# A one-core graph kernel: the second norm stores its rows packed by run instead of scattering them, and the gated edges spread them with a one-hot product

## The chip, the cores and the metric

The kernel runs on one core of one Trainium2 chip. The metric is the device time of one execution in microseconds. The core has five engines that run side by side and wait for each other by semaphores: TensorE (PE, with its weight loads as PEld), VectorE (DVE), ScalarE (ACT), GpSimd (POOL) and SyncE (SP), which here only issues transfers. A name with a q behind it (SPq, PEldq) is that engine's instruction queue.

## The reference, cut to what matters

Four graph layers follow each other on 50000 nodes and 50000 edges, with 128 float32 values in a row. Edges are sorted by their destination `dst`. The two stretches in question compute the second normalisation and the edge half of the third layer:

```
x = x + L1(h)                                  # batch norm of the second layer, added to x
h = maximum(layernorm(x), 0)
proj_node = h @ W_node
proj_edge = proj_node[dst]                     # one row for each edge: its destination's
proj_radial = edge_attr_32 @ W_edge
m_node = segment_sum(proj_edge * proj_radial, src, nodes)
h_node = layernorm(concat(h @ W_center, m_node) @ W_concat)
```

As the edges are sorted by destination, all edges of one destination lie side by side; such a stretch is called a run. A destination without an edge has no run.

## The kernel before, in words

All lists are padded to 98 steps of 512 rows, four tiles of 128 rows each. Phases follow each other, with a barrier between them: prepare, mean_edges, mean_nodes, attention_edges, attention_nodes, feed_forward, second_norm_nodes, gated_edges, gated_nodes, relation_edges and last_sum_nodes. In the rows, names that begin with n_ belong to a phase over nodes and names that begin with e_ to a phase over edges; the line numbers tell the phases apart. Each phase is a software pipeline written by hand: an engine's body for index i does its piece of step i, then its pieces of steps i-1, i-2 and so on, in the order in which they are written. No planner moves anything.

**second_norm_nodes** (L1954 to L2103). For a step: SP loads `ut` (L1983) and `x1` (L1986). ACT scales `ut` into `vt` (L2018). PE turns it (L2052, four transposes). DVE adds `x1` (L2088) and takes the moments of each row (L265, L272). ACT takes the root (L280), DVE makes scale and shift (L290, L297), ACT applies them and the ReLU into `h2` (L304, four instructions). PE turns `h2` (L2069), ACT copies it (L2025), PE multiplies it by the fused centre weights (L2060), DVE copies the product into `own` (L2102) and SP stores it (L1990). Beside that, POOL scatters each row of `h2` into the table `at_first`, at the place of the first edge of that node's run (L702, four indirect transfers a step, with the places that DVE copies at L2092). Rows without an edge fall outside the table and are dropped.

**gated_edges** (L2106 to L2316). For a step of 512 edges: SP loads the rows of `at_first` (`hd`, L2143), which are zero except at the first edge of a run, a row `keep` that is 0 at such an edge and 1 elsewhere (L2147), the node indices (L2150), the edge features (L2153) and the keys (L2156). PE turns `hd` (L2287). DVE runs a scan over the 512 columns (L2216), which carries each first row over its whole run and over the border of a step. PE multiplies the result by `w_node` (L2280) and the edge features by `w_edge` (L2293); DVE multiplies both (L2189), compares keys (L2232) and finds the last edge of each source in a half step (L2198). PE sums messages with equal source (L2313) and multiplies (L2302). POOL adds the rows to two tables in memory (L713, four indirect transfers a step, two a table), and the pair for one table waits until the pair of the step before has landed.

**Two earlier phases already work in the manner of the changed kernel.** mean_edges stores its runs packed with one transfer a step, at a row that comes from a register, and each store waits for the one before (L753, L754); attention_edges does the same (L1155, L1156) and lets PE write at columns that come from registers (L1514, registers loaded at L191). mean_nodes builds a one-hot table on DVE (L1026) and loads four blocks a step at registers' rows (L928, registers loaded at L183).

Of the kernel before, what the change touches and what calls it, by code (L numbers as in the profile page):

```python
# [7 lines left out]
ALU = mybir.AluOpType  # L8
# [26 lines left out]
STEP_START, TILE_FIRST, STEP_LAST, NODE_START = 0, 1, TILES, TILES + 1  # L35
# [118 lines left out]
def col_values_of(scratch, i):  # L154

    return scratch["col_tab"].rearrange("s a c -> s (a c)")[bass.ds(i, 1), :]


def keep_values_of(scratch, i):

    return scratch["col_tab"].rearrange("s a c -> s (a c)")[bass.ds(i, 1), 0:ROWS].rearrange(
        "a c -> (a c)").partition_broadcast(P)
# [146 lines left out]
class Kept:  # L309


    def __init__(self, nc, ctx, size):
# [45 lines left out]
        self.starts = tile("starts", [1, size.steps, NODE_START + TILES], I32)  # L358
# [30 lines left out]
def prepare(nc, size, a, scratch, out, k, idx_placed, row_tab):  # L389

    S = size.steps
    with Phase(nc, "prep") as ph:
# [43 lines left out]
        starts_tab = ph.sb("starts_tab", [S, NODE_START + TILES], I32)  # L436
# [11 lines left out]
        col_tab = ph.sb("col_tab", [S, 2, ROWS], BF16)  # L448
# [118 lines left out]
        def _(dve):  # L567
# [74 lines left out]
            dve.tensor_scalar(starts_tab[:, STEP_START:STEP_START + 1], runs[:, 0:1], -1.0, None, ALU.add)  # L642
            for t in range(1, TILES):
                dve.tensor_tensor(starts_tab[:, TILE_FIRST + t - 1:TILE_FIRST + t], runs[:, t * P:t * P + 1], runs[:, 0:1],
                                  ALU.subtract)
# [12 lines left out]
            done(dve.reciprocal(inv_deg[:, :], inv_deg[:, :]))  # L658
            dve.sem_inc(lists_ready, 1)
# [9 lines left out]
            dve.tensor_copy(starts_tab[:, NODE_START:NODE_START + TILES], runs_ahead[:, :])  # L669
            dve.wait_ge(lists_turned, 1)  # L670
# [1283 lines left out]
def second_norm_nodes(nc, size, scratch, k, held):  # L1954
# [4 lines left out]
    with Phase(nc, "n3") as ph:  # L1959
# [5 lines left out]
        first_edge, first_edge_ready = ph.made("first_edge", [P, TILES], 4, I32)  # L1965
        scattered = ph.dma_sems("scattered")
        pool_turn = ph.sem("pool_turn")
# [6 lines left out]
        ps_v, ps_h, ps_o = ph.banks("v"), ph.banks("h"), ph.banks("o")  # L1974
        block = ph.ctx.enter_context(nc.Block())

        @block.sync
        def _(sp):
# [13 lines left out]
            each_step(body, S, 5)  # L1992
            for u in range(SLOTS):
                sp.wait_ge(own_out[u], all_moved(S, u))

        @block.gpsimd
        def _(pool):
            def body(i, u):
                j = i - 3
                if live(j, S):  # L2000
                    pool.wait_ge(first_edge_ready, j + 1)
                    pool.wait_ge(h2_ready, j + 1)
                    scatter(pool, scratch["at_first"], at(h2, u - 3), at(first_edge, u - 3), size.rows - 1,
                            at(scattered, u - 3), pool_turn, j)
            run_steps(pool, body, S, 3)
            for u in range(SLOTS):
                pool.wait_ge(scattered[u], all_moved(S, u, TILES))

        @block.scalar
        def _(act):  # L2010
            bn.scalar(act, k)

            def body(i, u):
# [13 lines left out]
                if live(j, S):  # L2027
# [5 lines left out]
                    if begun(j - 4):  # L2033
                        act.wait_ge(at(scattered, u - 2), moved(j - 4, u - 2, TILES))
# [4 lines left out]
            each_step(body, S, 3)  # L2039
# [5 lines left out]
        def _(pe):  # L2045
            def body(i, u):
# [8 lines left out]
                if live(j, S):  # L2055
# [6 lines left out]
                    ins.then_inc(own_done, 1)  # L2062
                j = i - 2
# [7 lines left out]
            run_steps(pe, body, S, 3)  # L2071

        @block.vector
        def _(dve):
            bn.vector(dve)

            def body(i, u):
# [3 lines left out]
                if live(j, S):  # L2081
# [8 lines left out]
                    if begun(j - 4):  # L2090
                        dve.wait_ge(at(scattered, u - 1), moved(j - 4, u - 1, TILES))
                    dve.tensor_copy(at(first_edge, u - 1)[:, :],  # L2092
                                    k.first_edges[:, bass.ds(j, 1), :].rearrange("p a t -> p (a t)")
                                    ).then_inc(first_edge_ready, 1)
                    dve.wait_ge(x2_ready, j + 1)
                    norm.moments_of(dve, home(x2, held, j), j, u - 1)
# [629 lines left out]
```

## Time and profile before

| what | value |
|---|---|
| median of three runs | 5418.84 us (5415.64 to 5418.9) |
| the profiled execution | 5410.56 us |
| its span in the trace | 5408.7 us |
| second_norm_nodes, first issue to the next phase's first issue | 2570.55 to 3095.66 us |
| gated_edges, first issue to the next phase's first issue | 3095.66 to 3870.58 us |

```profile
span 5408.7 us, 79229 instructions
PE 3836.6 (71%) x17844; PEld 2569.3 (48%) x17844; DVE 3830.6 (71%) x11946; ACT 1962.8 (36%) x4351; POOL 3041.4 (56%) x2764
POOL 4777557776766200000677678888401677777730
PEclk9999955557999999999777698998898999999965
```

The first line is the span. The second has for each engine its busy microseconds, their share of the span and the number of instructions. The last two cut the span into 40 slices of 135 us: a digit of POOL is its busy share in tenths, a digit of PEclk the clock granted to TensorE in tenths of 2.4 GHz. Slices 20 to 22 (counted from 1) hold the second norm, slices 23 to 29 the gated edges. The profiled execution is 8.3 us shorter than the median.

### The profile page before, as it was taken

Reading aid. Unit: us, or ns where it says so; the run is one execution under the profiler, and the core shown is the slowest. Engines: PE = TensorE matmul, PEld = TensorE weight load, DVE = VectorE, ACT = ScalarE, POOL = GpSimd, SP = SyncE. Lnnn points to the kernel's source line nnn. Section 1 sums busy time; section 2 is a strip of 40 time slices with the busy share of each in tenths; the row PEclk is TensorE's granted clock in tenths of the full one; section 3 lists DMA queues with packets and bytes.
Section 4 is the critical chain, followed back from the end, with each engine's and each line's share of the span. In section 5 each row is a group of like instructions: output and inputs, shape, how many; then the busy total and the mean of one; then the engine's idle time right before and its main releaser. Section 6 shows DMA issues by size and latency. Waiting matters only on the chain. (4 is left out here: it accounts for less than half of the span.)

```text
span 5408.7 us, 79229 instructions
## 1 busy us (share of the span) xinstructions
PE 3836.6 (71%) x17844; PEld 2569.3 (48%) x17844; DVE 3830.6 (71%) x11946; ACT 1962.8 (36%) x4351; POOL 3041.4 (56%) x2764
## 2 busy tenths in 40 slices
PE   2888843334899976899556588778564889888830
PEld 1666733332577765444445476667321434333310
DVE  4787788882778758666555466666597978888856
ACT  1565533331233322455655422222265333333300
POOL 4777557776766200000677678888401677777730
PEclk9999955557999999999777698998898999999965
DMA  8676677765666449766776577777697111111149
GB/s 297 156 163 159 142 225 224 217 201 152 184 190 189 127 137 312 240 209 201 230 219 213 181 143 129 130 131 131 153 345 257 32 33 38 41 43 44 45 168 371
DMA packets 867235, 919.54 MB, mean 170 GB/s; under 512 B 119255, under 2 KB 569575, under 8 KB 866911
## 3 DMA queue, kind: packets, MB, share of 16 engines
q1 hardware_dynamic: 497162, 524.59, 33.4%
q0 software_dynamic: 131904, 146.31, 13.5%
q10 hardware_dynamic: 237845, 245.19, 13.2%
q8 instruction: 98, 1.61, 0.1%
q14 instruction: 226, 1.85, 0.1%
HBM read 523.13 MB, written 426.76 MB: 176 GB/s over the span
## 5 line engine op out<-in xcount | busy, mean ns | idle before, releaser
L702 POOL DMA_INDIRECT at_first_table<-n_h,n_first_edge x784 | 801.9, 1023 | 1075.7 <-POOLq L701 891.4
L2568 PE MATMUL e_m<-e_by_rel,rel_w 128*128 128x512 f32 x1568 | 718.7, 613 | 0.0
L691 POOL DMA_INDIRECT e_xs<-x_table,e_idx x392 | 378.5, 966 | 421.7 <-POOLq L690 306.8
L691 POOL DMA_INDIRECT e_x<-x,idx_placed x392 | 441.4, 1126 | 149.3 <-issue 66.7
L2482 DVE SCALAR_TENSOR_TENSOR e_by_rel<-e_y,e_part_t 128x512 f32<-128x512 f32 x784 | 476.2, 680 | 32.3 <-PE e_y L2583 25.9
L691 POOL DMA_INDIRECT e_hs<-h_table,e_idx x392 | 396.0, 1010 | 179.0 <-POOLq L690 96.1
L702 POOL DMA_INDIRECT rel_sum_table<-e_res,scat_placed x392 | 397.6, 1014 | 148.4 <-POOLq L690 71.7
L2568 PEld LDWEIGHTS e_m<-e_by_rel,rel_w 128*128 128x128 f32 x1568 | 302.2, 198 | 346.5 <-issue 346.5
L961 PE MATMUL n_m<-n_mean,n_pick 128*128 128x129 f32 x784 | 204.7, 442 | 322.6 <-DVE n_pick L1026 322.6
L304 ACT ACTIVATE n_h<-n_x,n_norm_shift,n_norm_rstd 128x128 f32<-128x128 f32 x684 | 280.8, 482 | 310.7 <-issue 219.1
L280 ACT ACTIVATE e_norm_std<-e_norm_moments,eps 128x4 f32<-128x4 f32 x196 | 58.3, 297 | 911.8 <-DVE e_norm_moments L272 911.8
L713 POOL DMA_INDIRECT sum_table<-e_res,e_target x196 | 305.3, 1557 | 92.2 <-issue 56.1
L713 POOL DMA_INDIRECT sum_high_table<-e_res,e_target x196 | 313.1, 1598 | 65.2 <-issue 44.8
L961 PEld LDWEIGHTS n_m<-n_mean,n_pick 128*128 128x128 f32 x784 | 175.6, 329 | 351.6 <-DVE n_pick L1026 351.6
L888 PE MATMUL e_c<-e_res,e_pick 128*128 128x130 f32 x1960 | 252.8, 287 | 65.5 <-ACT e_packed L829 65.4
L888 PEld LDWEIGHTS e_c<-e_res,e_pick 128*128 128x128 f32 x1960 | 240.5, 200 | 74.5 <-issue 74.4
L2052 PE MATMUL n_v<-ident,n_vt 128*128 128x128 f32 x392 | 88.7, 367 | 191.4 <-ACT n_vt L2018 191.2
L2280 PE MATMUL e_p<-w_node,e_hdt 128*128 128x128 f32 x784 | 119.1, 299 | 131.8 <-DVE e_hdt L2216 131.6
L2313 PE MATMUL e_s<-e_same,e_msg 128*128 128x256 f32 x784 | 204.2, 408 | 0.0
L2255 ACT ACTIVATE e_gate<-e_g 128x512 f32<-128x512 f32 x98 | 58.5, 597 | 384.5 <-PE e_g L2293 373.8
L2360 PE MATMUL n_z<-n_low,ident 128*128 128x512 f32 x196 | 108.9, 638 | 121.2 <-ACT n_zn L304 82.3
L1804 PE MATMUL ff_m<-ff_hb,ff 128*128 128x512 f32 x392 | 186.2, 598 | 11.0 <-ACT ff_hb L1783 11.0
(396 smaller groups left out, 9632.9 us busy)
## 6 DMA issues: line engine op xcount, KB each, us to landing
x_table<-n_x ACTq DMA_DIRECT2D x244, 256.0 KB, 4.2
n_x<-x_table SPq DMA_DIRECT2D x244, 256.0 KB
mean_runs_table<-e_packed SPq DMA_DIRECT2D x98, 260.0 KB
n_mean<-mean_runs_table SPq DMA_DIRECT2D x392, 65.0 KB
at_first_table<-zero ACTq DMA_DIRECT2D x1, 25088.0 KB, 85.6
e_edge<-edge128T SPq DMA_DIRECT2D x98, 256.0 KB
e_keep<-col_tab_table SPq DMA_DIRECT2D x196, 128.0 KB
n_x<-x SPq DMA_DIRECT2D x98, 256.0 KB
```

Of the source, the lines that this page charges most:

```text
L304: last = act.activation(out[:, t, :], x[:, t, :], func, bias=at(self.shift, u)[:, t:t + 1], scale=at(self.rstd, u)[:, t:t + 1])
L691: pool.indirect_dma_start(out=tile[:, t, :], out_offset=None, in_=table, in_offset=bass.IndirectOffsetOnAxis(ap=idx[:, col + t:col + t + 1 ...
L702: pool.indirect_dma_start(out=table, out_offset=bass.IndirectOffsetOnAxis(ap=idx[:, t:t + 1], axis=0), in_=tile[:, t, :], in_offset=None, ...
L713: pool.indirect_dma_start(out=table, out_offset=bass.IndirectOffsetOnAxis(ap=idx[:, t:t + 1], axis=0), in_=tile[:, t, :], in_offset=None, ...
L888: ins = pe.matmul(ps_c[b // HALVES][:, b % HALVES, :], at(pick, u - 10)[:, pick_at[t] + b, :], at(res, u - 10)[:, t, :], start=(t == b), s ...
L961: ins = pe.matmul(at(ps_m, u - 1)[t // HALVES][:, t % HALVES, :], at(pick, u - 1)[:, t, :], at(mean, u - 1)[:, t, 0:D + 1], start=True, st ...
L1804: ins = pe.matmul(flat(at(ps_m[n], u)), k.ff1[:, n, :], flat(at(hb, u)), start=True, stop=True)
L2280: ins = pe.matmul(ps_p[:, t, :], at(hdt, u - 1)[:, t, :], k.w_node[:, :], start=True, stop=True)
L2313: ins = pe.matmul(flat(at(ps_s, u))[:, half], at(msg, u)[:, t, :], at(same, u - 2)[:, t, :], start=(t % 2 == 0), stop=(t % 2 == 1))
L2360: pe.matmul(flat(at(ps_z, u)), k.ident[:, :], flat(at(low, u)), start=True, stop=False)
L2482: ins = dve.scalar_tensor_tensor(at(by_rel, u - 5)[:, r, :], flat(ps_y), float(r), at(part_t, u - 5)[:, :], ALU.is_equal, ALU.mult)
L2568: ins = pe.matmul(flat(at(ps_m, u - 6)), k.rel_w[:, r, :], at(by_rel, u - 6)[:, r, :], start=(r == 0), stop=(r == RELS - 1))
```

## The change

The second norm no longer scatters. Each step of `h2` is multiplied on PE by a one-hot table `pick`, which moves the rows of nodes that have an edge to the front, in order, and drops the others. Each tile's product is written into one shared bank `c` at a column that comes from a register (how many runs begin in the step before that tile), so that the four tiles close up; what a tile writes behind its last row is written over by the next tile. DVE copies the bank into `packt`, PE multiplies it by `w_node`, ACT copies the product into `packed`, and SP stores the 512 rows with one transfer into the new table `proj_runs` at a row from a register. What lies behind the step's last real row is written over by the next step's store, so each store waits for the one before. Where each row goes within its tile is counted once ahead of the steps, by one product with a triangle of ones.

The gated edges load, for each tile of 128 edges, the 128 rows of `proj_runs` that begin at the tile's first run (four transfers, rows from registers). A list of slots (which of these rows an edge wants) is compared with the partition number, and PE multiplies this one-hot table `sel` by the rows. Transposes, scan, `keep` and the product with `w_node` are gone there. The small tables in prepare get one more row each.

```
 second_norm_nodes
-            scatter(pool, scratch["at_first"], at(h2, u - 3), at(first_edge, u - 3), ...)
+   SP   j = i - 6: begin = starts_of(nc, k, j, NODE_START, 1)[0]
+                   sp.wait_ge(packed_ready, j + 1)
+                   sp.wait_ge(placed, 16 * j)
+                   sp.dma_start(run_rows(scratch["proj_runs"], begin, TILES), packed).then_inc(placed, 16)
+   ACT  j = i - 5: act.wait_ge(proj_done, j + 1)
+                   act.activation(packed, ps_r, ACT.Copy)
+   PE   j = i - 3: firsts = (0,) + tuple(offsets_of(nc, k, j, NODE_FIRST, TILES - 1, PE_ENGINE))
+                   pe.wait_ge(pick_ready, j + 1)
+                   pe.wait_ge(packt_ready, j)
+                   pe.matmul(ps_c[:, bass.ds(firsts[t], P)], h2[:, t, :], pick[:, t, :])    # t = 0..3
+   PE   j = i - 4: pe.wait_ge(packt_ready, j + 1)
+                   pe.wait_ge(packed_ready, j)
+                   pe.matmul(ps_r[:, t, :], packt[:, t, :], k.w_node)                       # t = 0..3
+   DVE  j = i - 2: dve.tensor_tensor(pick, place_row, spread(slot), ALU.is_equal)
+   DVE  j = i - 4: dve.wait_ge(pack_done, j + 1)
+                   dve.tensor_copy(packt, ps_c)
-   DVE  j = i - 1: dve.tensor_copy(first_edge, k.first_edges)
 gated_edges
-   SP   hd <- in_order(at_first);  keep <- keep_values
+   SP   proj[:, t, :] <- proj_runs[bass.ds(begins[t], P), :]                                # t = 0..3
+   SP   slot <- slot_values
-   PE   pe.transpose(ps_t[:, t, :], hd[:, t, :])                                            # t = 0..3
-   DVE  dve.tensor_tensor_scan(hdt, keep, ps_t, before, ALU.mult, ALU.add)
+   DVE  dve.tensor_scalar(sel, slot, k.place[:, 0:1], None, ALU.is_equal)
-   PE   pe.matmul(ps_p[:, t, :], hdt[:, t, :], k.w_node)
+   PE   pe.matmul(ps_p[:, t, :], sel[:, t, :], proj[:, t, :])
 prepare
+   DVE  dve.tensor_scalar(starts_tab[:, EDGE_START:EDGE_START + TILES], runs[:, ::P], -1.0, None, ALU.add)
+   DVE  dve.tensor_copy(col_tab[:, 2, :], tile_slot)
+   DVE  dve.tensor_scalar(starts_tab[:, NODE_FIRST:NODE_FIRST + TILES - 1], runs_ahead[:, 1:TILES], runs_ahead[:, 0:1])
```

On PE, in the middle of the second norm, one step stands like this before (n_v is the turned `vt`, n_o the product for `own`, n_h the turned `h2`):

```order
2539 L2052 MATMUL n_v<-ident,n_vt 128x128 x4
2540 L2060 MATMUL n_o<-w_center_cat,n_h2t 128x128 x4
2541 L2069 MATMUL n_h<-ident,n_h 128x128 x4
2542 L2052 MATMUL n_v<-ident,n_vt 128x128 x4
```

At the same place of the changed kernel (n_c is the packed bank, n_r its product with `w_node`):

```order
3077 L2073 MATMUL n_v<-ident,n_vt 128x128 x4
3078 L2081 MATMUL n_o<-w_center_cat,n_h2t 128x128 x4
3079 L199 TENSOR_LOAD starts
3080 L2091 MATMUL n_c<-n_pick,n_h 128x128
3081 L2091 ISA
3082 L2091 MATMUL n_c<-n_pick,n_h 128x128
3083 L2091 ISA
3084 L2091 MATMUL n_c<-n_pick,n_h 128x128
3085 L2091 ISA
3086 L2091 MATMUL n_c<-n_pick,n_h 128x128
3087 L2100 MATMUL n_r<-w_node,n_packt 128x128 x4
```

Two groups of four products come between the product for `own` and the turning of `h2`, and a load of registers ahead of them.

On DVE, in the middle of the second norm, one step before:

```order
4470 L290 RECIPROCAL n_norm_rstd<-n_norm_std 128x4
4471 L297 SCALAR_TENSOR_TENSOR n_norm_shift<-n_norm_moments,n_norm_rstd 128x4
4472 L2088 TENSOR_TENSOR n_x<-n_v,n_x 128x512
4473 L2092 COPY n_first_edge<-first_edges 128x4
4474 L265 BN_STATS n_norm_stats<-n_x 128x6 x4
4475 L272 BN_AGGR n_norm_moments<-n_norm_stats 128x2 x4
4476 L2102 COPY n_own<-n_o 128x512
```

and in the changed kernel:

```order
4525 L298 RECIPROCAL n_norm_rstd<-n_norm_std 128x4
4526 L305 SCALAR_TENSOR_TENSOR n_norm_shift<-n_norm_moments,n_norm_rstd 128x4
4527 L2136 TENSOR_TENSOR n_x<-n_v,n_x 128x512
4528 L273 BN_STATS n_norm_stats<-n_x 128x6 x4
4529 L280 BN_AGGR n_norm_moments<-n_norm_stats 128x2 x4
4530 L2144 TENSOR_TENSOR n_pick<-place_row,n_slot 128x512
4531 L2151 COPY n_packt<-n_c 128x512
4532 L2157 COPY n_own<-n_o 128x512
```

The small copy of places is gone, and two passes over 512 columns stand between the moments and the copy of `own`.

On SP, in the middle of the second norm of the changed kernel:

```order
2970 L2006 DMA sum_table<-n_own 128x512
2971 L191 TENSOR_LOAD starts
2972 L2014 ISA
2973 L2014 DMA proj_runs_table<-n_packed 128x4x128
2974 L1999 DMA n_ut<-ut_table 128x512
2975 L2002 DMA n_x<-x_table 128x512
```

The load of `ut` for the next step now stands behind the chained store; before, it stood right behind the store of `own`.

## Rows read from the trace of the kernel before

**Rows 1.** Busy time by stretch: mean_nodes, attention_edges, second norm, gated edges; columns first

```profile
core 0: us, PE busy (x) PEld busy (x) DVE busy (x) ACT busy (x) POOL busy (x), PEclk, DMA share, GB/s
690.00:1200.00 510.00, 200.93 (x770) 172.42 (x771) 446.03 (x1998) 172.72 (x466) 382.82 (x358) 0.50 0.76 224
1440.00:1980.00 540.00, 520.97 (x3373) 397.53 (x3371) 404.09 (x767) 167.99 (x285) 256.54 (x248) 0.99 0.53 155
2582.00:3087.00 505.00, 296.99 (x1555) 253.89 (x1553) 272.16 (x1252) 296.56 (x677) 385.37 (x392) 0.73 0.68 213
3118.00:3862.00 744.00, 583.75 (x3435) 501.28 (x3433) 462.34 (x1805) 171.95 (x288) 617.81 (x392) 0.89 0.71 123
```

**Rows 2.** Waits, second norm, 2640 to 3040 us: who waited for whom, total, times, longest

```profile
DVE n_first_edge L2092 <- DMA at_first_table<-n_h,n_first_edge: 162.9, 49, 6.4
ACT n_vt L2018 <- DMA n_ut<-ut_table: 44.1, 36, 2.0
```

**Rows 3.** Groups of instructions, same stretch: busy us, mean ns, idle us before

```profile
L702 POOL DMA_INDIRECT at_first_table<-n_h,n_first_edge x311 | 305.7, 983 | 94.9 <-issue 68.6 <-POOLq L701 22.3 <-DVE n_first_edge L2092 3.0
L2102 DVE COPY n_own<-n_o 128x512 f32<-128x512 f32 x77 | 50.7, 659 | 0.3 <-issue 0.3
L2025 ACT ACTIVATE n_h2t<-n_h 128x512 f32<-128x512 f32 x78 | 44.9, 575 | 0.7 <-PE n_h L2069 0.7
```

**Rows 4.** Timeline at both ends of the second norm: start, length, engine, line

```profile
2576.56 0.69 DVE L2088 TENSOR_TENSOR n_x<-n_v,n_x 128x512 f32<-128x512 f32 x1 [2.06 <-PE n_v L2052]
...
2579.35 0.69 DVE L2088 TENSOR_TENSOR held_rows<-n_v,n_x 128x512 f32<-128x512 f32 x1
2579.63 1.63 ACT L304 ACTIVATE n_h<-n_x,n_norm_shift,n_norm_rstd 128x128 f32<-128x128 f32 x4
...
2582.13 0.69 DVE L2088 TENSOR_TENSOR n_x<-n_v,n_x 128x512 f32<-128x512 f32 x1
2582.17 1.02 POOL L702 DMA_INDIRECT at_first_table<-n_h,n_first_edge  x1 [763.29 <-POOLq L701]
...
3085.82 0.98 POOL L702 DMA_INDIRECT at_first_table<-n_h,n_first_edge  x1 [0.30 <-issue]
3095.66 0.38 SPq L2143 DMA_DIRECT2D e_hd<-at_first_table  x1
```

**Rows 5.** Line 1026: min, median, max ns, first and last start

```profile
L1026 DVE TENSOR_TENSOR n_pick<-place_row,local x98: 691/692/727, 690.5 to 1204.0; 128x512 f32<-128x512 f32 x98
```

**Rows 6.** Timeline of PE in the gated edges, at the lower and the upper clock

```profile
3104.73 2.07 PE L2293 MATMUL e_g<-w_edge,e_edge 32*128 32x128 f32 x8
...
3114.11 0.60 PE L2287 MATMUL e_t<-ident,e_hd 128*128 128x128 f32 x4
...
3114.64 1.16 PE L2293 MATMUL e_g<-w_edge,e_edge 32*128 32x128 f32 x8
```

**Rows 7.** Timeline of SP in the attention edges, late: six chained stores in a row

```profile
1944.21 18.56 SPq L1156 DMA_DIRECT2D att_runs_table<-e_packed  x6
```

**Rows 8.** Register loads, by line: min, median, max ns

```profile
L183 SPq TENSOR_LOAD <-starts x392: 264/420/2507, 130.9 to 2207.9; - x196
L191 PEldq TENSOR_LOAD <-starts x98: 762/772/1290, 1423.8 to 1973.1; - x98
```

**Rows 9.** The page's DMA issues: size and median us to landing

```profile
x_table<-n_x ACTq DMA_DIRECT2D x244, 256.0 KB, 4.2
```

**Rows 10.** Line 713, the adds of the gated edges: min, median, max ns

```profile
L713 POOL DMA_INDIRECT sum_table<-e_res,e_target x196: 1552/1554/1696, 3118.3 to 3857.3; - x196
```

**Rows 11.** Waits and groups in the gated edges, 3200 to 3700 us

```profile
DVE e_target L2244 <- DMA sum_high_table<-e_res,e_target: 170.0, 65, 4.8
L2216 DVE TENSOR_TENSOR_SCAN e_hdt<-e_keep,e_hdt,e_t 128x512 f32<-128x512 bf16 x66 | 84.0, 1273 | 0.0
```

**Rows 12.** Timeline of SP in mean_nodes: four loads at registers' rows

```profile
1001.14 1.88 SPq L928 DMA_DIRECT2D n_mean<-mean_runs_table  x4
```

**Rows 13.** Timeline in prepare

```profile
49.86 0.29 DVE L666 TENSOR_SCALAR prep_below<-prep_near,prep_block_first 98x128 f32<-98x128 f32 x1 [7.23 <-DMA prep_near<-search_table,prep_part_i]
```

More of the change, by code:

```diff
@@ L357, in __init__ @@
         self.local = tile("local", [P, size.steps, TILES])
-        self.starts = tile("starts", [1, size.steps, NODE_START + TILES], I32)
+        self.starts = tile("starts", [1, size.steps, STARTS], I32)
         self.last_start = size.rows
@@ L1964, in second_norm_nodes @@
         h2, h2_ready = ph.made("h2", [P, TILES, D], 4)
-        first_edge, first_edge_ready = ph.made("first_edge", [P, TILES], 4, I32)
-        scattered = ph.dma_sems("scattered")
-        pool_turn = ph.sem("pool_turn")
+        upper, there = ph.sb("upper", [P, P], BF16), ph.sb("there", [P, S * TILES], BF16)
+        slot, slot_step, ranked = ph.sb("slot", [P, S, TILES]), ph.sem("slot_step"), ph.sem("ranked")
+        pick, pick_ready = ph.made("pick", [P, TILES, P])
+        packt, packt_ready = ph.made("packt", [D, TILES, P])
+        packed, packed_ready = ph.made("packed", [P, TILES, D], 3)
+        pack_done, proj_done, placed, emptied = (ph.sem(n) for n in ("pack_done", "proj_done", "placed", "emptied"))
         h2t, h2t_ready = ph.made("h2t", [D, TILES, P])
@@ L1991, in body @@
                                  ).then_inc(at(own_out, u - 5), 16)
-            each_step(body, S, 5)
+                j = i - 6
+                if live(j, S):
+                    begin = starts_of(nc, k, j, NODE_START, 1)[0]
+                    sp.wait_ge(packed_ready, j + 1)
+                    if j:
+                        sp.wait_ge(placed, 16 * j)
+                    sp.dma_start(run_rows(scratch["proj_runs"], begin, TILES), at(packed, j)[:, :, :]).then_inc(placed, 16)
+            each_step(body, S, 6)
             for u in range(SLOTS):
                 sp.wait_ge(own_out[u], all_moved(S, u))
[L1996 to L2007, printed above, removed]
+            sp.wait_ge(placed, 16 * S)
         @block.scalar
@@ L2038, in body @@
                     norm.std_of(act, k, j, u - 1)
-            each_step(body, S, 3)
+                j = i - 5
+                if live(j, S):
+                    act.wait_ge(proj_done, j + 1)
+                    if j >= 3:
+                        act.wait_ge(placed, 16 * (j - 2))
+                    act.activation(at(packed, j)[:, :, :], ps_r[:, :, :], ACT.Copy).then_inc(packed_ready, 1)
+            each_step(body, S, 5)
             for u in range(SLOTS):
@@ L2045, in _ @@
         def _(pe):
+            pe.wait_ge(slot_step, 2)
+            pe.matmul(ps_c[:, 0:S * TILES], upper[:, :], there[:, :], start=True, stop=True).then_inc(ranked, 1)
+            pe.wait_ge(emptied, 1)
             def body(i, u):
@@ L2062, in body @@
                     ins.then_inc(own_done, 1)
+                j = i - 3
+                if live(j, S):
+                    firsts = (0,) + tuple(offsets_of(nc, k, j, NODE_FIRST, TILES - 1, PE_ENGINE))
+                    pe.wait_ge(pick_ready, j + 1)
+                    if j:
+                        pe.wait_ge(packt_ready, j)
+                    for t in range(TILES):
+                        ins = pe.matmul(ps_c[:, bass.ds(firsts[t], P)], at(h2, j)[:, t, :], at(pick, j)[:, t, :],
+                                        start=True, stop=True)
+                    ins.then_inc(pack_done, 1)
+                j = i - 4
+                if live(j, S):
+                    pe.wait_ge(packt_ready, j + 1)
+                    if j:
+                        pe.wait_ge(packed_ready, j)
+                    for t in range(TILES):
+                        ins = pe.matmul(ps_r[:, t, :], at(packt, j)[:, t, :], k.w_node[:, :], start=True, stop=True)
+                    ins.then_inc(proj_done, 1)
                 j = i - 2
```

105 lines of the change are left out of this document (63 added, 42 removed).

## The prediction

> **What bounds the kernel now.** I read the page's slices first, to find the phases, then the busy time by stretch. The second norm runs 505 us for 98 steps, 5.15 us a step. POOL is busy 385 of them, PE 297, ACT 297, DVE 272 [rows 1]. POOL's share looks like slack, but the groups show otherwise: a scatter takes 983 ns and each is followed by about 0.3 us that nothing but issue explains; 68.6 us of such gaps stand beside 311 scatters, of 94.9 us idle in all [rows 3]. Four times (0.983 + 0.305) is 5.15 us, exactly the step. The waits say who pays: DVE stands 162.9 us in 400 before it may copy places, until the scatter of four steps earlier has landed [rows 2]. The timeline closes the case: 504.6 us lie between the start of the first scatter and the end of the last, 98 times 5.149, and the next phase issues its first transfer 8.9 us later [rows 4]. So the second norm is bound by the rate at which POOL issues.
>
> The gated edges are bound the same way. An add takes 1.554 us [rows 10]; with the same 0.305 us four make 7.44 us, and 744 us over 98 steps are 7.59 [rows 1]. DVE waits 2.6 us a step for the adds (170.0 us, 65 times) [rows 11]. Whatever the change takes from DVE and PE there is slack already.
>
> **The change part by part, second norm.** The scatters go, 5.15 us a step. What is late next? Four candidates.
>
> DVE. It is busy 272 us in 98 steps [rows 1], 2.78 each. Added are `pick`, the same operation as line 1026 with 0.69 us [rows 5], and the copy of the bank, as `own` with 0.66 us [rows 3]. That makes 4.13 us a step, from which the small copy of places comes off. This is the lower end. Upper end: before the first scatter the additions of `x1` start 2.79 us apart [rows 4], waits on the root included, and `own` isn't in these steps yet; plus 0.66, 0.69 and 0.66 that is 4.80. mean_nodes, a phase of the same build, keeps DVE busy 446 of 510 us [rows 1], 87%; 4.13 through 0.87 is 4.72. I take 4.72.
>
> PE. It has two groups of four turns and one group of products now, and gets two more groups of products. A group of four float32 products lasts 1.16 us at the upper clock (2.4 GHz) and 2.07 at the lower (1.2 GHz); four turns last 0.60 [rows 6], but the group behind starts after 0.53, so the lengths overstate. 3 x 1.16 + 2 x 0.60 is 4.68 as upper end; at 0.53 / 0.60 of it 4.1. At the lower clock, by 2.07 / 1.16, some 7.3. Which clock? It was granted at 0.50 with PE busy 39% of a stretch, 0.73 with 59%, 0.89 with 78% and 0.99 with 96% [rows 1]. 4.1 of 4.8 us is 86%, so I expect 0.93 to 0.97. With 7% of the time at the lower clock (granted 0.965) the step is 1 / (0.93 / 4.72 + 0.07 / 7.3) = 4.83; without any, 4.72. I take **4.8**.
>
> ACT. 297 us in 98 steps is 3.03 [rows 1], plus 0.58 for `packed` (as L2025 [rows 3]): 3.6. But it is tied to PE: `packed` of one step lets PE multiply by `w_node`, behind which PE turns `h2`, on which ACT's next copy waits. 1.16 + 0.60 for PE [rows 6], then 0.58 for the copy, 1.63 for the four applications [rows 4] and 0.58 for `packed` are 4.55, the short root left out, in lengths that overlap by a tenth as PE's do. This ring lies just below DVE's time.
>
> SP. The stores are a chain. A transfer of 256 KB lands after 4.2 us [rows 9], but six chained stores of the same shape stand 18.56 us from the first's start to the last's end [rows 7], 3.6 apart, so the chain holds a step of 4.8. The Trainium skill ("DMA: Bandwidth & Descriptors", section "Anatomy of one DMA") gives a transfer about 2 us of fixed cost plus its bytes at 436 GB/s, so an estimate by that page is 2.6 us for such a store; by it the chain would leave 2.2 us of slack in a step, by the page's landing row 0.6. The register load on SP takes 0.42 us in the median and 2.5 at most, PE's 0.77 [rows 8] but in its queue, under the product for `own`. The next `ut` is issued behind the store; ACT waits for `ut` 44.1 us in 400 today [rows 2], so this path is near too.
>
> Sum for the phase: before, 525.1 us from its first issue (2570.55) to the next phase's (3095.66). After: 6.0 until the first addition [rows 4], about 1.0 for counting the slots and clearing the bank, 98 x 4.8 = 470.4, less 5 as the first four steps lack their later parts, then a drain. Behind the last addition come moments, root, scale, application, pack, copy, product, copy, store: some 14 us by the same rows, with the store's landing, and about 5 for barrier and first issue (8.9 before with a landing in it [rows 4]). 6.0 + 1.0 + 470.4 - 5 + 14 + 5 = 491.4, so **-33.7 us**.
>
> **Gated edges.** DVE loses the scan, 1.27 us [rows 11], and gets a comparison over 512 columns; PE loses four turns. Both are hidden under POOL's 7.59 us and gain nothing. SP gets eight transfers a step for five, at 0.47 us each (four in 1.88 [rows 12]), 3.8 us, and a register load of up to 2.5 [rows 8]: 6.3, still under 7.59. While the pipe fills nothing hides it: SP's four first steps need 3.8 us each and a register load where five transfers took 2.4, against shorter work on PE and DVE. I take +1.5, between -3 and +4. The POOL chain itself stays at 98 x 7.59.
>
> **Prepare.** The cast of 512 columns falls into the 7.23 us in which DVE waits for a gather [rows 13]; the two small ones cost 0.2. Nothing.
>
> Together -32 us. The profiled execution lies 8.3 us under the median; the same difference against the median gives 5418.8 - 32 = **5387 us**. It breaks even where the step is 5.12 us, as 98 x 0.32 is what is left of the gain. A difference of 0.2% (11 us) is about what a measurement of this kernel can tell from none.
>
> **The rivals.**
> - *DVE runs dense.* Pick and copy fill the gaps in which DVE waited for the root, and the step is 4.3. For it: nothing but waits separates 4.13 from 4.72. Against: mean_nodes' 87%. 98 x 0.5 = 49 less: 5338 us. Chance 0.15.
> - *Transfers take the place of POOL.* Chained store, then `ut` behind it: 0.33 to 0.5 us of issue each, a register load and 4.2 us of landing, and the step is 5.05. For it: the waits on `ut` and the landing of 4.2. Against: chained stores 3.6 us apart, four `ut` buffers. 98 x 0.25 = 25 more: 5411 us. Chance 0.12.
> - *PE at the lower clock (slower).* Pack, product and turn stand in a ring with DVE and ACT, so PE waits in each step, and if the clock falls there a step costs 7.3. It decides where more than 21% of the time is at 1.2 GHz: (0.79 / 4.72 + 0.21 / 7.3) is 1 / 5.1, a granted clock of 0.90. At 0.80, with 40% of the time, the step is 1 / (0.6 / 4.72 + 0.4 / 7.3) = 5.5: 5387 + 98 x 0.7 = 5456 us. For it: 0.73 in this very phase. Against: PE has twice the work, and a PE that is the bound is busy, which [rows 1] show with 0.99. Chance 0.11.
> - *GpSimd is held in the gated edges.* The new comparison with 512 columns keeps POOL from its adds, which are the bound there. 98 x 0.5 = 49 more if each delays one add by its whole length: 5436 us. Against: adds take 1552, 1554 and at most 1696 ns over 196 of them [rows 10], while DVE is busy 62% of the time [rows 1]. Chance 0.03. The Trainium skill ("SBUF — State Buffer", section "SBUF: two separate sides") says that a DVE instruction in a 2-port mode locks GpSimd out of the port through which it writes descriptors; by that rule adds under the comparison would lengthen, and by the rows above none of today's DVE work does that.
> - *SP becomes the bound of the gated edges*, at 8 us a step, if each register load takes its longest and transfers issue slower than 0.47: 98 x 0.45 = 44 more, 5431 us. Chance 0.04.
>
> **How the numbers follow.** The forecast, with a step of 4.6 to 5.0 and a range of its own of 5367 to 5407, has 0.55. Below lies the dense case (0.15), above the others (0.30). The range of 8 in 10 takes in most of the dense case and goes over the transfers' case into the slower ones: 5344 to 5425. Faster by over 0.2%: 0.55, 0.15 and a quarter of the transfers' case, 0.72. Within 0.2%: the rest of it and the rim of the forecast, 0.10. Slower: 0.18.
>
> **What would show it.** Right: no POOL in the second norm, x additions 4.6 to 5.0 us apart, DVE busy over 80% of the phase, a granted clock over 0.93 there, adds in the gated edges at 1.554 us with 0.305 between them and that phase within 5 us of before. Wrong: a step of over 5.1 with PE or ACT the longest waited for and a clock under 0.9 (the clock's case), with SP waiting on its own store (the transfers'), or a step near 4.2 (dense); adds longer than 1.56 us; SP without slack between its transfers in the gated edges.

## The result and the profile after

| kernel | median | runs | ratio to the kernel before, 95% interval |
|---|---|---|---|
| before | 5417.24 us | 5415.11 to 5418.9 (4) | 1 |
| changed | 5369.44 us | 5366.85 to 5378.8 (4) | 0.9915 [0.9898, 0.9932] |

The changed kernel is faster by 47.8 us in the medians, by 37 to 55 us in the interval. 5387 was forecast, with a range of 5344 to 5425. In the profiled executions the span fell by 43.6 us, from 5408.7 to 5365.1. The page of the changed kernel, with the same lines as shown of before:

```profile
span 5365.1 us, 81380 instructions
PE 3950.3 (74%) x19021; PEld 2675.5 (50%) x19021; DVE 3882.7 (72%) x12051; ACT 2011.5 (37%) x4449; POOL 2653.5 (49%) x2372
POOL 4777557776766300000000188888302677777720
PEclk9999955556999999999999988888897999999965
```

In slices 20 to 22, the second norm (its last 120 us reach into slice 23), POOL's digits are now 0, where before they were 6 or 7, and PEclk is 9 where it was 6 or 7. Phase by phase, from first issue to the next phase's first issue:

| phase | before | changed | difference | forecast |
|---|---|---|---|---|
| second norm | 525.1 | 481.4 | -43.7 | -33.7 |
| gated edges | 774.9 | 773.4 | -1.5 | +1.5 |
| the other nine | 4108.7 | 4110.3 | +1.6 | 0 |

Among the other nine, mean_edges is 7.1 us shorter and relation_edges 9.0 us longer. In the profiled runs of this study they vary from 606 to 615 and from 1054 to 1065 us, with unchanged code, so such pieces of a span aren't effects of the change. The same holds for the gated edges' -1.5 us: the five runs e1, e2, e3, e6 and e7 below have that phase's code as the changed kernel has it, and it takes 774.3 to 777.2 us there. The busy time of the second norm and the gated edges, which answers to the last two rows of [rows 1] (us of the stretch, then PE, PEld, DVE, ACT, POOL, granted clock, DMA share, GB/s):

```profile
2574.00:3033.00 459.00, 399.21 (x3097) 358.61 (x3096) 390.85 (x1350) 342.69 (x774) 0.00 (x0) 1.00 0.80 258
3065.00:3809.00 744.00, 584.77 (x3083) 502.05 (x3081) 399.71 (x1818) 173.21 (x290) 614.81 (x392) 0.83 0.70 126
```

The x additions of the second norm stand 4.72 us apart on average, 5.14 before; this average is called the step below (the single distances vary, their median is 4.62). PE is busy 87% of the stretch, DVE 85%, ACT 75%, and the clock is granted at 1.00. No engine stands out. The waits from 2640 to 3000 us (who waited for whom: us in total, times, longest) say more; they answer to [rows 2]:

```profile
ACT n_h2t L2036 <- PE n_h L2108: 80.1, 76, 1.7
PEld n_o L2081 <- ACT n_h2t L2036: 37.3, 77, 0.5
DVE n_norm_rstd L298 <- ACT n_norm_std L288: 30.9, 73, 1.0
ACT n_vt L2029 <- DMA n_ut<-ut_table: 9.6, 21, 1.0
```

ACT waits in each step for PE to turn `h2`, and PE then waits for ACT's copy of it. The timeline of one step shows the circle (start, length, engine, line, operation; in brackets the idle time before it and what ended it):

```profile
2802.55 0.58 ACT L2055 ACTIVATE n_packed<-n_r 128x512 f32<-128x512 f32 x1
...
2803.28 1.13 PE L2100 MATMUL n_r<-w_node,n_packt 128*128 128x128 f32 x8 [0.21 <-ACT n_packed L2055]
...
2804.24 0.60 PE L2108 MATMUL n_h<-ident,n_h 128*128 128x128 f32 x4
...
2804.88 0.60 ACT L2036 ACTIVATE n_h2t<-n_h 128x512 f32<-128x512 f32 x1 [1.04 <-PE n_h L2108]
...
2805.61 1.65 ACT L312 ACTIVATE n_h<-n_x,n_norm_shift,n_norm_rstd 128x128 f32<-128x128 f32 x4
...
2807.17 0.28 ACT L288 ACTIVATE n_norm_std<-n_norm_moments,eps 128x4 f32<-128x4 f32 x1
2807.36 0.57 ACT L2055 ACTIVATE n_packed<-n_r 128x512 f32<-128x512 f32 x1
```

From one copy into `packed` to the next lie 4.81 us, and they are filled without a gap by packed 0.58, product 1.13, turn 0.60, copy of `h2t` 0.60, four applications 1.65 and the root 0.28, 4.84 in lengths that overlap a little. The only idle time ahead of ACT in it, 1.04 us, is under PE's two groups. DVE has gaps beside it. So the candidate is a ring between ACT and PE: PE turns `h2` (j = i-2) only behind the product by `w_node` (j = i-4), which waits until ACT's last copy of the body has emptied the bank.

### The profile page after: what moved, and what is told of

Its sections match the earlier page's. It is cut to its first block and busy times, and to the rows that moved or that the text cites. A ratio compares the mean times of both kernels' runs of the same rounds, so it can differ in the third digit from the quotient of the medians.

```text
span 5365.1 us, 81380 instructions
## 1 busy us (share of the span) xinstructions
PE 3950.3 (74%) x19021; PEld 2675.5 (50%) x19021; DVE 3882.7 (72%) x12051; ACT 2011.5 (37%) x4449; POOL 2653.5 (49%) x2372
## 5 line engine op out<-in xcount | busy, mean ns | idle before, releaser
L714 POOL DMA_INDIRECT at_first_table<-n_h,n_first_edge x392 | 415.4, 1060 | 189.6 <-POOLq L713 97.5
L2297 DVE TENSOR_TENSOR e_target<-e_shift,dump_row 128x4 int32<-128x4 f32 x98 | 16.3, 166 | 304.6 <-DMA sum_high_table<-e_res,e_target 304.5
L2362 PE MATMUL e_s<-e_same,e_msg 128*128 128x256 f32 x784 | 225.1, 439 | 0.0
L2334 PE MATMUL e_p<-e_proj,e_sel 128*128 128x128 f32 x784 | 129.4, 316 | 127.3 <-DVE e_sel L2269 127.1
L1816 PE MATMUL ff_m<-ff_hb,ff 128*128 128x512 f32 x392 | 186.8, 600 | 10.4 <-ACT ff_hb L1795 10.4
L2334 PEld LDWEIGHTS e_p<-e_proj,e_sel 128*128 128x128 f32 x784 | 115.5, 222 | 157.2 <-issue 83.1
```

The costliest lines, as they stand in the source:

```text
L714: pool.indirect_dma_start(out=table, out_offset=bass.IndirectOffsetOnAxis(ap=idx[:, t:t + 1], axis=0), in_=tile[:, t, :], in_offset=None, ...
L1816: ins = pe.matmul(flat(at(ps_m[n], u)), k.ff1[:, n, :], flat(at(hb, u)), start=True, stop=True)
L2334: ins = pe.matmul(ps_p[:, t, :], at(sel, u - 1)[:, t, :], at(proj, u - 1)[:, t, :], start=True, stop=True)
L2362: ins = pe.matmul(flat(at(ps_s, u))[:, half], at(msg, u)[:, t, :], at(same, u - 2)[:, t, :], start=(t % 2 == 0), stop=(t % 2 == 1))
```

## The experiments

The theory: the ring ACT packed, PE product, PE turn, ACT copy sets the step of 4.72 us. The rivals: DVE sets it, as the prediction had it, or the load of `ut`.

**e1: PE turns `h2` ahead of the pack and the product.**

```
 PE   after the turn of v and the product for own:
+   j = i - 2: wait h2_ready, h2t_ready; pe.transpose(ps_h, h2)     # was behind the product by w_node
    j = i - 3: load registers; pe.matmul(ps_c, h2, pick)
    j = i - 4: pe.matmul(ps_r, packt, w_node)
-   j = i - 2: ...
```

> PE turns h2 ahead of the pack and of the product with w_node, in the second norm; nothing else differs from the changed kernel. Ring theory (ACT's packed lets PE multiply by w_node, behind which PE turns h2, on which ACT's next copy waits, 4.7 us a step): the 80 us in 360 that ACT waits for the turned h2 go, the step falls to 4.2 to 4.4 us and the time by 30 to 45 us under the changed kernel. DVE theory (DVE's own work is the bound at 4.7): the step stays at 4.66 and the time within 5 us.

Measured: 5339.86 us (5332.56 to 5349.16), ratio 0.9869 [0.9849, 0.9888], the kernel before in the same job 5407.45. The second norm takes 453.6 us against 481.4, its step 4.445 us. The rows of the waits, 2640 to 2990 us, and of the busy time:

```profile
ACT n_vt L2029 <- DMA n_ut<-ut_table: 76.0, 66, 3.3
DVE n_norm_rstd L298 <- ACT n_norm_std L288: 14.7, 20, 1.7
...
2574.00:3005.00 431.00, 377.64 (x3028) 345.97 (x3028) 385.97 (x1355) 334.27 (x766) 0.00 (x0) 0.98 0.86 277
```

ACT's wait for PE's turn is gone. The same instructions, in another order on one engine, take 28 us less in the phase: the ring was the bound. The gain stays just short of the expectation (a step of 4.2 to 4.4, 30 to 45 us). What is late next is the load of `ut`, 76 us of waits where it was 9.6.

**e2: DVE without the one-hot comparison** (after the first two steps it is not made anew).

```
-   dve.tensor_tensor(pick, place_row, spread(slot), ALU.is_equal).then_inc(pick_ready, 1)
+   if j < 2: (the same)   else: dve.sem_inc(pick_ready, 1)
```

> The one-hot table pick of the second norm is built for the first two steps alone and used again for the others (the rows packed are then other ones); 0.62 us a step is gone from DVE. DVE theory: the step falls by 0.5 to 0.6 us, 50 to 60 us less than the changed kernel. Ring theory: DVE has slack of 0.4 us a step already, the step stays at 4.6 to 4.7 and the time within 8 us.

Measured: 5370.35 us, ratio 0.9927 [0.9909, 0.9946]; the phase 479.2 us, the step 4.687. Waits, 2640 to 2980 us, and busy time:

```profile
ACT n_h2t L2036 <- PE n_h L2108: 72.7, 73, 1.4
DVE n_norm_rstd L298 <- ACT n_norm_std L288: 66.1, 72, 1.2
...
2574.00:3033.00 459.00, 395.14 (x3062) 354.98 (x3063) 341.88 (x1277) 343.46 (x775) 0.00 (x0) 0.98 0.82 262
```

DVE has 49 us less to do (390.85 to 341.88), and the phase is 2 us shorter. The time went into DVE's wait for the root, 66 us where it is 29 in the same stretch of the changed kernel. DVE was not the bound.

**e3: the scatter put back beside the new path** (the changed kernel, with POOL's block, the copy of places and its waits as before).

```
+   POOL j = i - 3: scatter(pool, at_first, h2, first_edge, ...)
+   ACT  j = i - 2: act.wait_ge(scattered, moved(j - 4))
+   DVE  j = i - 1: dve.wait_ge(scattered, moved(j - 4)); dve.tensor_copy(first_edge, first_edges)
```

> The changed kernel with the old scatter put back beside the new path in the second norm (its table is read by nobody). If POOL's issue was the bound, the step returns to 5.15 us and the time to 5369 + 98 x 0.49 = 5417 plus a tail of 5: 5413 to 5425, as the kernel before. If the gain had come from elsewhere (fewer small transfers, a barrier), the step stays under 5.0 and the time under 5400.

Measured: 5425.7 us (5417.28 to 5437.78), ratio 1.0032 [1.0019, 1.0045]. The phase takes 540.6 us, its step is 5.27. Groups and waits, 2640 to 3000 us:

```profile
L714 POOL DMA_INDIRECT at_first_table<-n_h,n_first_edge x272 | 278.4, 1024 | 83.0 <-issue 54.9 <-POOLq L713 20.1 <-DVE n_first_edge L2158 7.9
...
ACT n_h2t L2052 <- PE n_h L2126: 94.0, 68, 3.9
DVE n_first_edge L2158 <- DMA at_first_table<-n_h,n_first_edge: 63.0, 57, 2.8
```

POOL bounds again: four scatters of 1.024 and four gaps of 0.305 (83.0 over 272) are 5.32. A scatter has grown from 983 ns [rows 3] by 41, which carries 0.16 us a step. So with the scatters back the whole gain is gone. The kernel is even slower than the one before (its interval lies above 1), by 15.5 us in this phase, which is about what the longer scatters cost. The upper end expected, 5425, was missed by 0.7 us.

**e6 and e7: the loads of the second norm a step earlier on SP**, by putting SP's two stores one body later, with e1's order of PE (e6) and without (e7).

```
-   j = i - 5: sp.dma_start(sum, own)            -   j = i - 6: sp.dma_start(proj_runs, packed)
+   j = i - 6: sp.dma_start(sum, own)            +   j = i - 7: sp.dma_start(proj_runs, packed)
```

> e1_turn_first, and SP's stores in the second norm stand one body later, so that the load of ut goes out one step earlier. In e1_turn_first ACT waits 77.7 us in 360 for ut. If the loads' time is what is left of the bound, the step falls from 4.45 to 4.2 to 4.3, 15 to 25 us less than e1_turn_first. If the transfers' throughput is (DMA engines busy 86% of the phase at 4.45), it stays over 4.4.

> The changed kernel with only SP's loads one step earlier; the order on PE is as it was. Ring theory (ACT and PE, 4.7 us): nothing moves, the step stays 4.66 to 4.73 and the time within 6 us of the changed kernel. If the load of ut was part of the bound at 4.7 too, the step falls by over 0.1 us, 10 us or more.

Measured: e6 5322.73 us (5317.21 to 5324.93), ratio 0.9827 [0.9804, 0.9849]; e7 5372.1 us, ratio 0.9915 [0.989, 0.994]. The second norm takes 433.0 us in e6, its step is 4.22; in e7 479.1, with ACT's wait for PE's turn at 85.4 us. Waits of e6, 2640 to 2960 us, and busy time:

```profile
PE n_c L2099 <- DVE n_packt L2151: 33.0, 75, 0.8
ACT n_norm_std L288 <- DVE n_norm_moments L280: 32.7, 75, 0.8
...
2574.00:2980.00 406.00, 360.75 (x3017) 340.15 (x3018) 378.40 (x1348) 345.76 (x765) 0.00 (x0) 0.98 0.90 292
```

Now PE and ACT wait for DVE, which is busy 93% of the stretch and in these rows waits for no other engine, only 13.2 us for its own moments. The wait for `ut` has left the rows. The DMA engines are busy 90% here; no run separates them from DVE as the next bound. An earlier load is worth nothing while the ring stands (e7) and 20.6 us once it is broken (453.6 to 433.0). e6 beats both kernels: its interval lies wholly below that of the changed kernel.

**e8: half of the adds in the gated edges.**

```
-   add_rows(pool, sum_high, res, target, (2, 3), added_high, ...)
+   pool.sem_inc(added_high, 32)
```

> The gated edges leave out the two adds a step into the second table (half of the messages are missing in the result). If POOL's issue is the bound of that phase, its step falls from 7.55 us to what comes next: the landing of the first table's pair before the next pair, 6.0 to 6.3 us, so 120 to 150 us less. If the phase was bound by something beside POOL, under 50 us.

Measured: 5266.75 us, ratio 0.9735 [0.9709, 0.9761]; the gated edges take 674.3 us against 773.4. The row of POOL, 3150 to 3600 us:

```profile
L725 POOL DMA_INDIRECT sum_table<-e_res,e_target x138 | 226.5, 1642 | 223.1 <-POOLq L724 185.6 <-ACT e_res L2312 18.9 <-issue 18.6
```

POOL bounds this phase, as the prediction had it, but only down to some 6.5 us a step; then POOL's queue holds the adds for 185.6 us, and in the order of the kernel what stands there is the wait for the landing of the pair ahead. So 99 us came off, where 120 to 150 were expected.

**e4, e5, e9, e10, e11: what holds GpSimd's adds.** The changed kernel's adds (min, median, max ns, first and last start), beside [rows 10], which had only the first of the two tables:

```profile
L725 POOL DMA_INDIRECT sum_table<-e_res,e_target x196: 1552/1553/1729, 3069.0 to 3803.8; - x196
L725 POOL DMA_INDIRECT sum_high_table<-e_res,e_target x196: 1552/1553/1819, 3072.9 to 3807.5; - x196
```

and of the kernel before, the second table:

```profile
L713 POOL DMA_INDIRECT sum_high_table<-e_res,e_target x196: 1552/1554/1803, 3122.3 to 3861.0; - x196
```

Most adds take 1.553 us, some up to 1.8: 72 of 392 take over 1.57 us before, 47 after. All adds together take 618.4 us before and 614.9 after, where 392 times 1.553 are 608.8. In the five other traces with the same code in this phase they take 615.1 to 616.0 us, with 52 to 61 long ones. Five edits of the changed kernel's gated edges, all on DVE:

```
e4  + dve.tensor_tensor_scan(extra, slot, place_row, 0.0, mult, add)     # both inputs in SBUF
e5  + dve.tensor_tensor_scan(extra, slot, ps_t, 0.0, mult, add)          # second input in PSUM
e9  + dve.tensor_scalar(extra, slot, place, None, is_equal)              # the comparison for sel, twice
e10 + dve.tensor_copy(ps_x, ps_t)                                        # PSUM to PSUM
        each ahead of the comparison for sel, 512 columns
e11 - dve.tensor_scalar(same, keys, mine[:, t], None, is_equal)          # 256 columns, four a step
    + dve.tensor_tensor(same, keys, mine[:, t] spread, is_equal)
```

> A scan over 512 columns, as the one removed, is put ahead of the comparison in each step of the gated edges; its result is used by nobody. If POOL's adds are the bound of that phase (7.55 us a step), the time stays within 4 us of the changed kernel. If DVE's relief there gave part of the gain, 20 to 120 us more.

> As e4_scan_too, but the extra scan reads one input from PSUM, as the scan that the change removed did. In e4_scan_too the adds of GpSimd lasted 632.3 us in all for 614.9 without the scan, their gaps the same. If it is the second input from SBUF that holds GpSimd, the adds are back at 615 to 619 us and the gated edges within 4 us of the changed kernel's 773; if it is DVE's longer work itself (one scan more in the ring of the step), the phase stays near 792.

> The changed kernel with one more instruction on DVE in each step of the gated edges, in the place where the extra scan stood: the comparison of the slots with the partition number a second time, 512 columns from SBUF into a table that nothing reads, about 0.48 us. What is asked is which kind of DVE work lengthens GpSimd's adds. Theory A, time on DVE: what counts is how long DVE is at work on SBUF while an add is issued. The scan of 1.27 us added 17.4 us to the adds' sum, so 0.48 us adds about 6.6: the adds sum to 619 to 624 us against 614.9, the phase of 773 grows to 777 to 783. Theory B, kind of instruction: the comparison, which DVE runs faster than its other passes over 512 columns, is what holds the adds; then a second one of the sort does as much as the scan or more: adds of 628 us and over, phase 787 and over. Theory C, only instructions with two inputs of 512 columns hold the adds: 613 to 617 us, phase 770 to 776. The whole kernel: ratio to the kernel before 0.993 by A, 0.995 or more by B, 0.992 by C.

> The changed kernel with one more instruction on DVE in each step of the gated edges, in the place where the extra scan and the second comparison stood: a copy of 512 columns from one PSUM bank to another, about 0.66 us, which touches no SBUF. The second comparison of 0.54 us, in SBUF, added 6.2 us to the sum of GpSimd's adds. Theory A, the instruction itself holds the adds through SBUF: a copy inside PSUM holds none; adds sum to 613 to 617 us (614.9 without it) and the phase stays at 771 to 776. Theory B, any more work on DVE at this place shifts the comparisons and reductions behind it under the adds, and those hold them: then 0.66 us does at least what 0.54 did, adds of 620 to 625 us and a phase of 779 to 785.

> The changed kernel with the comparison of keys in the gated edges written as an operation of two SBUF inputs (the second a column spread over 256 columns) in place of an operation of one input and a scalar; it computes the same. Four of them a step take 1.25 us now and about 1.7 then (0.42 each, as the reduction over as many columns). Theory A, the adds are held by instructions of one SBUF input that DVE runs faster than a column a clock (by the Trainium skill, page 'SBUF - State Buffer', section 'Who interferes with whom', the forms that take the port pair which GpSimd shares): the adds' sum falls to 609 to 612 us (392 of 1.553 are 608.8) though DVE works longer. Theory B, time on DVE counts, whatever the form: 0.45 us more a step add some 5 us, 618 to 622 us.

Measured (ratios to the kernel before; the sum of all 392 adds' lengths, and how many are over 1.57 us):

| kernel | ratio, 95% interval | DVE work added a step | adds' sum | long | phase |
|---|---|---|---|---|---|
| changed | 0.9915 [0.9898, 0.9932] | | 614.9 | 47 | 773.4 |
| e4 | 0.9955 [0.9941, 0.9969] | 1.22 us | 632.3 | 156 | 792.1 |
| e5 | 0.9942 [0.9923, 0.9961] | 1.21 us | 625.3 | 138 | 786.7 |
| e9 | 0.9933 [0.9916, 0.9949] | 0.54 us | 621.1 | 92 | 781.0 |
| e10 | 0.9925 [0.9907, 0.9944] | 0.70 us | 619.7 | 87 | 782.5 |
| e11 | 0.9934 [0.9917, 0.9952] | 0.18 us | 634.3 | 156 | 789.7 |

The groups of the second table's adds, 3150 to 3600 us (busy us, mean ns), of the changed kernel:

```profile
L725 POOL DMA_INDIRECT sum_high_table<-e_res,e_target x120 | 190.1, 1584 | 36.6 <-issue 34.8 <-DMA sum_table<-e_res,e_target 1.5 <-POOLq L724 0.3
```

of e4:

```profile
L725 POOL DMA_INDIRECT sum_high_table<-e_res,e_target x116 | 193.8, 1671 | 35.4 <-issue 34.1 <-ACT e_res L2320 0.6 <-DMA sum_table<-e_res,e_target 0.6
```

and of e11, with the comparison that was rewritten (371 ns in the changed kernel):

```profile
L725 POOL DMA_INDIRECT sum_high_table<-e_res,e_target x117 | 196.0, 1675 | 35.7 <-issue 32.9 <-DMA sum_table<-e_res,e_target 1.5 <-POOLq L724 0.7
L2285 DVE TENSOR_TENSOR e_same<-e_keys,e_mine 128x256 f32<-128x256 int32 x233 | 82.9, 417 | 0.0
```

More work on DVE lengthened the adds in all five, and the phase by 7.6 to 18.7 us (the six traces with unchanged code of the phase lie between 773.4 and 777.2). Of the whole kernels' times only e4's interval lies apart from the changed kernel's. Of the expectations, e4 fell between its two (16 us more, where within 4 or over 20 was expected). e5's, that an input in PSUM frees the adds, was not met: 10.4 us of e4's 17.4 stay. e9 came out as time on DVE would have it (621.1 of 619 to 624). e10 fell between its two theories, and e11 came out opposite to its theory A and beyond B: 0.18 us more of DVE in a step, and 19.4 us more of adds. So neither time on DVE nor the form of the added instruction explains all five.

The traces say more when each add is set beside what DVE is doing as it begins. Counted are the adds that find a DVE instruction under way: begun at least 60 ns ahead of the add and still running 100 ns into it. Each entry is how many of them are long (over 1.57 us), of how many:

| DVE is at | before | changed | e4 | e5 | e9 | e10 | e11 |
|---|---|---|---|---|---|---|---|
| comparison of keys, `same` | 15 of 31 | 6 of 11 | 53 of 53 | 61 of 62 | 30 of 39 | 21 of 23 | 89 of 89 |
| search of the last edge, two inputs | 44 of 48 | 31 of 42 | 44 of 49 | 37 of 41 | 40 of 52 | 53 of 60 | 58 of 66 |
| comparison for `sel` | - | 4 of 4 | 25 of 25 | 19 of 19 | 7 of 7 | 6 of 6 | 2 of 2 |
| product into `msg`, one input in PSUM | 0 of 34 | 0 of 43 | 2 of 39 | 1 of 48 | 0 of 36 | 1 of 33 | 0 of 26 |
| the old scan (one input in PSUM) or the extra instruction | 8 of 72 | - | 17 of 17 | 1 of 17 | 3 of 3 | 2 of 6 | - |

Between 4 and 19 long adds of each trace stand outside these rows. What the edits changed most is how many adds begin under the comparison of keys: 11 in the changed kernel, 53 in e4, 62 in e5, 89 in e11. How much an add then loses is in the median about the same for both forms of that comparison, 127 ns in e4 (one input and a scalar) and 122 in e11 (two inputs); e11's larger sum comes from more such adds and from fourteen that lose 0.4 to 0.8 us (e4 has eight over 0.3). Here is one add of e11 that begins under a comparison, and then one with DVE idle beside it:

```profile
3212.81 0.42 DVE L2285 TENSOR_TENSOR e_same<-e_keys,e_mine 128x256 f32<-128x256 int32 x1
3213.00 1.68 POOL L725 DMA_INDIRECT sum_high_table<-e_res,e_target  x1 [0.30 <-issue]
...
3245.14 1.55 POOL L725 DMA_INDIRECT sum_high_table<-e_res,e_target  x1 [0.30 <-issue]
```

Of the adds that begin under a scan, 17 of 17 are long with both inputs of the scan in SBUF, and few with one in PSUM (1 of 17 in e5, and 8 of 72 for the scan that the change removed). The forms do differ in what happens to DVE (min, median, max ns; first the changed kernel, then e11): the form with a scalar is itself stretched to up to 666 ns, the form with two inputs never is.

```profile
L2285 DVE TENSOR_SCALAR e_same<-e_keys,e_mine x392: 333/342/666, 3050.4 to 3770.1; 128x256 f32<-128x256 int32 x196
L2285 DVE TENSOR_TENSOR e_same<-e_keys,e_mine x392: 409/419/427, 3054.6 to 3790.7; 128x256 f32<-128x256 int32 x196
```

These are counts from traces; no run shifts an add alone, so that the meeting itself is the cause is argued, though closely. By which port or wait an add is held stays open.

## Why the prediction was right, and where it was off

**POOL bounds the second norm: right.** With the scatters gone the step fell from 5.14 to 4.72 us; with the scatters back beside the new work it is 5.27 (e3).

**The step, 4.8 forecast, 4.72 measured: the size close, the reason wrong.** DVE was named as what is late next. It wasn't: taking 49 us off DVE gave 2 (e2), reordering PE gave 28 (e1). The step of the prediction that failed is the ring of ACT and PE, "4.55 ... This ring lies just below DVE's time". The sum left out the root, 0.28 us, which the timeline shows inside the ring, and took a tenth off for overlap; the links add up to 4.84 and the ring runs at 4.72 to 4.81. The value for DVE, 4.72 by the share of another phase, agreed with the result by chance: DVE's own busy time was sized well (4.13 less the small copy; 390.85 us in 97 steps are 4.03), but not its place.

**The clock: off.** 0.93 to 0.97 was expected and 1.00 granted, with PE busy 87% of the stretch. So the 0.1 us that was added for the lower clock didn't come. PE's own time was right: 4.1 forecast, 399.21 over 97 steps are 4.12. The slower rival (clock under 0.90 in this phase) falls with it; even e3, where PE is busy 386.14 of 490 us, was granted 0.98.

**The sum of the phase, 491.4 forecast, 481.4 measured.** First addition 6.8 us (7.0 forecast); 97 steps from 2568.88 to 3020.99 us in 452.1, 4.66 each with the short first ones (465.4 forecast, 98 of 4.8 less 5); from the last addition to the next phase 22.5 (19 forecast). The steps are 13.3 us under, the tail 3.5 over. Of the 13.3, a whole step of 4.8 was counted too often: 98 additions have 97 distances, and the drain was added from the last addition on. The other 8.5 are the step's size. The tail holds the last two chained stores (one row below for both, the second begins 2.5 us behind the first), and the next phase's first load follows 3.9 us behind the second:

```profile
3020.99 0.69 DVE L2136 TENSOR_TENSOR held_rows<-n_v,n_x 128x512 f32<-128x512 f32 x1
...
3037.03 2.92 SPq L2014 DMA_DIRECT2D proj_runs_table<-n_packed  x2
...
3043.49 0.38 SPq L2200 DMA_DIRECT2D e_proj<-proj_runs_table  x1
```

**Transfers: right, and near.** The chained store never set the step, down to 4.22 us in e6. The 2.6 us that the prediction worked out from the Trainium skill rest on a section about transfers that GpSimd issues, and this store is SP's; measured are 3.6 us between chained stores in a busy stretch [rows 7] and 2.5 in the drain above. The load of `ut` was called near; it was 0.28 us a step away, as e1 shows.

**DVE dense at 4.3: not in the changed kernel.** e6 reaches such a step, but only with two other bounds out of the way: 4.22 us with DVE busy 93%.

**Gated edges.** +1.5 us was forecast for the fill, between -3 and +4: the first add stands 25.5 us behind the phase's first issue, 22.7 before, so +2.8. "The POOL chain itself stays at 98 x 7.59", 743.8 us: it took 744.3 before and 740.1 in the changed kernel, but 741.8 to 744.9 in the five other traces with the same code, so it stayed within what such runs vary by. What failed here is the sentence on GpSimd, "none of today's DVE work does that": it rested on one of the two tables' rows [rows 10], where adds reach 1696 ns; the other's reach 1803, and the kernel before has 9.6 us of lengthened adds in all. After the change it is 6.1 us, and 6.3 to 7.2 in the five other traces. That isn't the scan's doing: only 8 of the 72 adds that begin under it are long, 0.7 us together, as much as the 4 under the new comparison. What shrank are the adds under the search of the last edge (6.2 to 3.6 us) and under the comparison of keys (1.8 to 0.7). The rival's 49 us did not come.

On this the Trainium skill ("SBUF — State Buffer", section "Who interferes with whom") says that forms such as `tensor_scalar`, with one SBUF input, can take the pair of ports that GpSimd uses, and that a `tensor_tensor` with both inputs in SBUF takes only the pair's read interface, where it holds GpSimd's reads; it infers that such a `tensor_tensor` doesn't keep GpSimd from writing descriptors. The trace agrees that either form can lengthen GpSimd's indirect transfers (53 of 53 adds in e4, 89 of 89 in e11); whether it is a read or a write that waits, no run here shows.

**Prepare: nothing, as forecast.** The phase took 70.8 us before and 70.2 after.

**The total.** -32 forecast; -43.6 in the spans: -43.7 second norm (10.0 better than forecast), -1.5 gated edges and +1.6 elsewhere, both no more than unchanged code varies by. The forecast thus came near partly by luck: it named the wrong bound behind POOL, with a value for it that happened to lie beside the ring's, and the term for the clock and the step counted once too often made the phase too long.

## What to carry to other kernels

When several engines come out within a tenth of each other, write the ring down link by link, short instructions included, and compare it with the busiest engine before you name the bound; here 0.28 us decided which it was. In a pipeline written by hand, look at what stands ahead of a short instruction that another engine waits for: moving four transposes ahead of two groups of products was worth 28 us, and a load issued a step earlier 21 more, in that order only. Where a resource is said to be free, read the longest and the sum of all its rows, not the median of one line. And before a phase's difference of a microsecond or two is explained, see how far the phase varies in other runs of the same code.

## What the runs showed of the hardware

- GpSimd's indirect adds of 1.553 us become 1.6 to 1.8 us, and up to 2.5 us in e4, mostly where they begin under certain DVE instructions (the table above). Where DVE was at a product with one input in PSUM, 4 of 259 were long.
- How much DVE work is added says little: 1.22 us more in a step cost 0.18 us of adds in e4, 0.18 us more cost 0.20 in e11.
- A comparison of 256 columns takes 342 ns in the median with one SBUF input and a scalar, but up to 666; with two SBUF inputs it takes 419, and 427 at most.
- Scatters lengthened as well, from 983 to 1024 ns, with DVE busy 375.67 of 490 us beside them (e3) in place of 272.16 of 505 [rows 1]; that DVE's work is the cause was not tested there.
- The granted clock was 1.00 with PE busy 87% of the stretch (second norm of the changed kernel), 0.98 with 89% (e6) and with 79% (e3), 0.83 with 79% (gated edges of the changed kernel) and 0.89 with 78% (gated edges before [rows 1]). The busy share of a stretch alone doesn't order them.
